# Mixture of experts: first products spread over 32 rounds, every eighth low part on VectorE, rotation tables scaled in the product of the layers

**Profile.** The page is one execution under the profiler, slowest core; times in us unless marked ns, Lnnn a source line. Parts: engine busy times, 40 slices in busy tenths (PEclk is TensorE's granted clock), DMA queues, the critical chain, the costliest instruction groups (busy, mean ns, idle before and its releaser), DMA issues. The chain is left out here.

```text
span 450.6 us, 5720 instructions; the slowest of 8 cores (446.7 to 450.6 us)
## 1 busy us (share of the span) xinstructions
PE 380.7 (84%) x2010; PEld 166.7 (37%) x2010; DVE 272.0 (60%) x505; ACT 235.7 (52%) x505; POOL 164.3 (36%) x159
## 2 busy tenths in 40 slices
PE   3957899999899889699998686995978887969885
PEld 2612232332232232343432241662336642336642
DVE  0495645765664657464987279854867525767422
ACT  2652255363456546468776356423577343586243
POOL 3345019208504400005779427210854301854110
PEclk9976899999999999899999995578998989997888
DMA  7980000000000000197000000000030000120000
GB/s 190 328 267 2 1 1 1 0 1 0 0 1 0 3 0 1 20 299 245 1 1 0 1 0 0 0 1 0 5 68 13 1 0 1 23 60 4 1 0 23
DMA packets 4436, 17.65 MB, mean 39 GB/s; under 512 B 852, under 2 KB 1876, under 8 KB 3416
## 3 DMA queue, kind: packets, MB, share of 16 engines
q1 hardware_dynamic: 4408, 17.29, 13.2%
HBM read 15.19 MB, written 0.26 MB: 34 GB/s over the span
## 5 line engine op out<-in xcount | busy, mean ns | idle before, releaser
L788 DVE TENSOR_REDUCE max_wide<-psum 128x1 f32<-128x512 f32 x64 | 41.1, 684 | 20.0 <-PE psum L472 19.8
L658 ACT ACTIVATE probs<-psum 128x512 f32<-128x512 f32 x64 | 36.6, 593 | 24.2 <-PE psum L503 22.3
L386 POOL TENSOR_TENSOR rot<-turned_halves 128x512 f32<-128x512 f32 x16 | 20.1, 1265 | 76.1 <-DVE turned_halves L781 76.1
L923 POOL TENSOR_TENSOR hidden_parts<-hidden_gated,hidden_parts 128x512 f16<-128x512 f32 x32 | 38.6, 1231 | 24.9 <-ACT hidden_parts L992 24.8
L470 PE MATMUL psum<-angle_hi,rot_hi 128*128 128x512 f16 x64 | 24.1, 418 | 13.3 <-DVE max_wide L788 9.5
L1927 ACT ACTIVATE l_probs<-psum,l_negmax,l_rq 128x128 f32<-128x128 f32 x64 | 28.4, 458 | 11.6 <-DVE l_negmax L2002 7.5
L1070 DVE TENSOR_TENSOR hidden_gated<-hidden,psum 128x512 f32<-128x512 f32 x32 | 21.7, 682 | 11.7 <-PE psum L942 6.8
L1660 POOL TENSOR_TENSOR l_probs<-l_probs,l_prob_inverse 128x256 f32<-128x256 f32 x32 | 19.1, 612 | 21.1 <-DVE l_prob_inverse L2007 21.1
L498 PE MATMUL psum<-rot_hi,angle_hi 128*128 128x512 f16 x64 | 24.9, 390 | 1.6 <-ACT probs L658 1.0
L992 ACT ACTIVATE hidden_parts<-hidden_gated 128x512 f16<-128x512 f32 x32 | 20.0, 629 | 9.2 <-DVE hidden_gated L1070 9.2
L500 PE MATMUL psum<-rot_hi,angle_lo 128*128 128x512 f16 x64 | 24.5, 383 | 0.0
(11 more groups left out here) (330 smaller groups left out, 911.4 us busy)
## 6 DMA issues: line engine op xcount, KB each, us to landing
l_weights<-in_l_weights SPq DMA_DIRECT2D x2, 2075.5 KB, 16.9
keys<-in_keys SPq DMA_DIRECT2D x1, 2048.0 KB, 17.5
values<-in_values SPq DMA_DIRECT2D x1, 2048.0 KB, 23.8
values<-values SPq DMA_DIRECT2D x14, 128.0 KB, 2.3
l_consts<-in_l_consts SPq DMA_DIRECT2D x1, 1104.0 KB, 8.6
w_groups<-in_rel_w SPq DMA_DIRECT2D x1, 1088.0 KB, 8.7
wp_raw<-in_rel_wp SPq DMA_DIRECT2D x1, 1024.0 KB, 11.8
ss_weights<-in_ss_weights SPq DMA_DIRECT2D x1, 812.0 KB
```

The source lines that it names most:

```text
L386: nc.gpsimd.tensor_tensor(rot[:, r], half[:, r % 2, 0], half[:, r % 2, 1], ALU.add).then_inc(rot_ready, 1)
L658: nc.scalar.activation(probs[j % 2][:, 2 * pair + rr], score_ps[rr], ACT.Exp, scale=SCALE).then_inc(exped, 1)
L788: nc.vector.tensor_reduce(max_wide[:, k, pair, rr, 8:9], rough_ps[rr], AX_X, ALU.max).then_inc(maxed, 1)
L923: nc.gpsimd.tensor_tensor(hg_parts[x % (BEHIND + 1)][:, 1], hg[x % BEHIND][:], hg_parts[x % (BEHIND + 1)][:, 0], ALU.subtract).then_inc(lo ...
```

**Timings so far.**

| what | us |
| --- | --- |
| time, median of three runs (lowest) | 455.61 (452.67) |
| the profiled execution's own time | 452.41 |
| its span on the slowest core | 450.6 |
| first gate spread of the rounds starts (L942) | 205.9 |
| last gate spread of the rounds starts (L942) | 249.0 |
| low parts on POOL, first and last start (L923) | 208.2, 251.6 |
| one round early: spread at 213.08, next at 214.59, seven matmuls | 1.51 |
| POOL's idle time ahead of L923, from 205.5 to 254, after its first wait of 19.0 | 5.9 |
| PE's weight load and matmul of the second product waiting for POOL's low part | 10.8 and 2.5 |
| DVE waiting for POOL's low part | 4.9 |

**Task.**

```python
x = layernorm(x + attention(x))
x = layernorm(x + relative_attention_and_experts(x))
x = layernorm(x + state_space(x))
x = layernorm(x + two_local_attention_layers(x))

# experts: 32 of them, hidden size 128, four gates of a token are not zero
h = relu(einsum('bsd,edh->bseh', x2, keys))
moe_out = einsum('bseh,ehd,bse->bsd', h, values, gate)

# a layer of the local attention, per head
q = l2norm(q) * qs
k = l2norm(k) * ksc
q = q * cos * scale + rotate_half(q) * sin * scale
k = k * cos / scale + rotate_half(k) * sin / scale
```

**Modification.** The first products that are not made ahead are spread over all 32 rounds, five in eight rounds, into four PSUM banks in turn in place of two. The second product comes four rounds behind in place of three. The low parts of experts 3, 11, 19 and 27 are written by VectorE, the other 28 by GpSimd. `scale_tables` is gone: the host's constant tables carry the constant factor, and `turn_halves` multiplies by the gain and the table in one instruction.

```diff
@@ -866,7 +866,26 @@
 
 TOP = 4
 
-AHEAD, BEHIND = 12, 3
+AHEAD, BEHIND = 12, 4
+H_BANKS = (6, 7, 0, 1)
+LOW_ON_VECTOR = range(3, NE, 8)
+
+
+def hidden_by(x):
+
+    return min(NE, AHEAD + 5 * (x + 1) // 8)
+
+
+def new_hidden(x):
+
+    return range(hidden_by(x - 1), hidden_by(x))
+
+
+def lows_before(x):
+
+    vector = sum(n in LOW_ON_VECTOR for n in range(x + 1))
+    return x + 1 - vector, vector
+
 
 WARM_PRODUCTS = 2
 
@@ -895,11 +914,11 @@
         hg_parts = [ph.sb(f"hidden_parts{k}", [P, 2, T], F16) for k in range(BEHIND + 1)]
         loaded, set_up, affine, x2_ready, x2_high, x2_low, logits, exped, gate_ready, gate_turned, gate_mid, gate_low, chain = (ph.sem(f"p3_{n}") for n in (
             "loaded", "set_up", "affine", "x2_ready", "x2_high", "x2_low", "logits", "exped", "gate", "gate_turned", "gate_mid", "gate_low", "dve_chain"))
-        h_ready, rectified, spread, gated, high_ready, low_ready, used = (ph.sem(f"p3_{n}") for n in (
-            "h_ready", "rectified", "gates_spread", "gated", "hidden_high", "hidden_low", "hidden_used"))
+        h_ready, rectified, spread, gated, high_ready, pool_low, vector_low, used = (ph.sem(f"p3_{n}") for n in (
+            "h_ready", "rectified", "gates_spread", "gated", "hidden_high", "pool_low", "vector_low", "hidden_used"))
         logit_ps = c.bank[4][:, 0:NT * NE].rearrange("p (j e) -> p j e", j=NT)
         gate_ps = c.bank[5][0:NE, :]
-        h_ps, g_ps, out_ps = c.bank[6:8], c.bank[2:4], halves_of(c.bank[4])
+        h_ps, g_ps, out_ps = [c.bank[b] for b in H_BANKS], c.bank[2:4], halves_of(c.bank[4])
 
         def wide(a):
             return a.to_broadcast([P, NT, NE])
@@ -919,9 +938,10 @@
                 pool.wait_ge(set_up, 1)
                 nc.gpsimd.memset(run_on[:, :, 0:1], 0.0).then_inc(set_up, 1)
                 for x in range(NE):
-                    pool.wait_ge(high_ready, x + 1)
-                    nc.gpsimd.tensor_tensor(hg_parts[x % (BEHIND + 1)][:, 1], hg[x % BEHIND][:], hg_parts[x % (BEHIND + 1)][:, 0],
-                                            ALU.subtract).then_inc(low_ready, 1)
+                    if x not in LOW_ON_VECTOR:
+                        pool.wait_ge(high_ready, x + 1)
+                        nc.gpsimd.tensor_tensor(hg_parts[x % (BEHIND + 1)][:, 1], hg[x % BEHIND][:], hg_parts[x % (BEHIND + 1)][:, 0],
+                                                ALU.subtract).then_inc(pool_low, 1)
 
             @block.tensor
             def _(pe):
@@ -932,9 +952,9 @@
                     return nc.tensor.matmul(to, parts[:, 0, of], by[:, 0], start=False, stop=stop)
 
                 def hidden(x):
-                    if x >= 2:
-                        pe.wait_ge(rectified, x - 1)
-                    multiply(h_ps[x % 2], c.key_parts, slice(P * x, P * x + P), x2_parts, True, True).then_inc(h_ready, 1)
+                    if x >= len(H_BANKS):
+                        pe.wait_ge(rectified, x - len(H_BANKS) + 1)
+                    multiply(h_ps[x % len(H_BANKS)], c.key_parts, slice(P * x, P * x + P), x2_parts, True, True).then_inc(h_ready, 1)
 
                 def spread_gates(x):
                     if x >= 2:
@@ -942,7 +962,10 @@
                     nc.tensor.matmul(g_ps[x % 2], c.pick[:, x], gate_parts[:], start=True, stop=True).then_inc(spread, 1)
 
                 def apply_values(x):
-                    pe.wait_ge(low_ready, x + 1)
+                    if x in LOW_ON_VECTOR:
+                        pe.wait_ge(vector_low, lows_before(x)[1])
+                    else:
+                        pe.wait_ge(pool_low, lows_before(x)[0])
                     multiply(c.bank[4], c.value_parts, slice(P * x, P * x + P), hg_parts[x % (BEHIND + 1)], x == 0, x == NE - 1).then_inc(used, 1)
 
                 norm.tensor(pe, NORM_LN2, resid)
@@ -970,8 +993,8 @@
                 for x in range(NE + BEHIND):
                     if x < NE:
                         spread_gates(x)
-                    if x + AHEAD < NE:
-                        hidden(x + AHEAD)
+                    for n in new_hidden(x):
+                        hidden(n)
                     if x >= BEHIND:
                         apply_values(x - BEHIND)
                 norm.tensor(pe, NORM_FFN0, resid)
@@ -982,7 +1005,7 @@
                     act.wait_ge(h_ready, x + 1)
                     if x >= AHEAD + 2:
                         act.wait_ge(gated, x - AHEAD - 1)
-                    nc.scalar.activation(h[x % (AHEAD + 2)][:], h_ps[x % 2], ACT.Relu,
+                    nc.scalar.activation(h[x % (AHEAD + 2)][:], h_ps[x % len(H_BANKS)], ACT.Relu,
                                          scale=HIDDEN_SCALE / (WEIGHT_SCALE * X2_SCALE)).then_inc(rectified, 1)
 
                 def narrow(x):
@@ -1002,8 +1025,8 @@
                         nc.scalar.activation(gate_parts[NE:2 * NE, :], mid[:], ACT.Copy).then_inc(gate_mid, 1)
                     rectify(x)
                 for x in range(NE):
-                    if x + AHEAD < NE:
-                        rectify(x + AHEAD)
+                    for n in new_hidden(x):
+                        rectify(n)
                     narrow(x)
                     if x in SPLIT_BESIDE:
                         l, n = divmod(SPLIT_BESIDE.index(x), L_PIECES)
@@ -1061,13 +1084,17 @@
 
                 for x in range(NE):
 
-                    if x in (8, 16):
-                        c.local[x // 16].scale_tables(dve, c.local_consts)
                     dve.wait_ge(rectified, x + 1)
                     dve.wait_ge(spread, x + 1)
                     if x >= BEHIND:
-                        dve.wait_ge(low_ready, x - BEHIND + 1)
+                        for low, n in zip((pool_low, vector_low), lows_before(x - BEHIND)):
+                            if n:
+                                dve.wait_ge(low, n)
                     nc.vector.tensor_tensor(hg[x % BEHIND][:], h[x % (AHEAD + 2)][:], g_ps[x % 2], ALU.mult).then_inc(gated, 1)
+                    if x - 1 in LOW_ON_VECTOR:
+                        dve.wait_ge(high_ready, x)
+                        nc.vector.tensor_tensor(hg_parts[(x - 1) % (BEHIND + 1)][:, 1], hg[(x - 1) % BEHIND][:],
+                                                hg_parts[(x - 1) % (BEHIND + 1)][:, 0], ALU.subtract).then_inc(vector_low, 1)
                     if x - 2 in SPLIT_BESIDE:
                         l, n = divmod(SPLIT_BESIDE.index(x - 2), L_PIECES)
                         c.local[l].low(dve, n)
@@ -1506,12 +1533,10 @@
         self.whole, self.o = self.take(L_SPLIT), self.take(NT * P, NT)
         self.w1, self.w2, self.vec = self.take(2 * HID), self.take(3 * P, 3), self.take(13)
         assert self.at == L_COLS
-        self.tab = c.sb(f"l_tab{l}", [P, 4, T])
 
         room = c.local[0].whole.bitcast(F16) if l else c.sb("l_split0", [P, 2 * L_SPLIT], F16)[:]
         self.parts = room.rearrange("p (k n) -> p k n", k=2)
-        self.here, self.tables_done, self.split_high, self.split_low = (c.sem(f"l_{n}{l}") for n in (
-            "here", "tables_done", "split_high", "split_low"))
+        self.here, self.split_high, self.split_low = (c.sem(f"l_{n}{l}") for n in ("here", "split_high", "split_low"))
 
     def take(self, n, q=None):
         part = self.all[:, self.at:self.at + n]
@@ -1540,13 +1565,6 @@
         cols = slice(T * n, T * n + T)
         self.nc.vector.scalar_tensor_tensor(out=self.parts[:, 1, cols], in0=self.whole[:, cols], scalar=WEIGHT_SCALE,
                                             in1=self.parts[:, 0, cols], op0=ALU.mult, op1=ALU.subtract).then_inc(self.split_low, 1)
-
-    def scale_tables(self, dve, consts):
-        dve.wait_ge(self.here, 16)
-        dve.wait_ge(consts.here, 32)
-        for k in range(4):
-            self.nc.vector.tensor_scalar(self.tab[:, k], consts.tables[:, k], self.vec[:, k:k + 1], (8.0 if k < 2 else 1.0) * NORM_SCALE ** 0.5 / QKV_SCALE,
-                                         ALU.mult, ALU.mult).then_inc(self.tables_done, 1)
 
 
 class LocalConstants:
@@ -1980,9 +1998,11 @@
                                 dve.wait_ge(k_summed, NT * l + mm + 1)
                             else:
                                 dve.wait_ge(q_summed, NT * l + mm + 1)
-                        nc.vector.tensor_tensor(th[i % TH][:, 1], bank[2 * (i % 2) + 1], w.tab[:, 2 * q + 1], ALU.mult)
+                        nc.vector.scalar_tensor_tensor(out=th[i % TH][:, 1], in0=bank[2 * (i % 2) + 1], scalar=w.vec[:, 2 * q + 1:2 * q + 2],
+                                                       in1=consts.tables[:, 2 * q + 1], op0=ALU.mult, op1=ALU.mult)
                         dve.wait_ge(squared, 2 * NT * l + i + 1)
-                        nc.vector.tensor_tensor(th[i % TH][:, 0], bank[2 * (i % 2)], w.tab[:, 2 * q], ALU.mult).then_inc(halves, 1)
+                        nc.vector.scalar_tensor_tensor(out=th[i % TH][:, 0], in0=bank[2 * (i % 2)], scalar=w.vec[:, 2 * q:2 * q + 1],
```

(6 more changed lines are left out.)

**Outcome.** The kernel now needs 1.6% less time.

The time fell from 455.61 to 446.33 us (medians). The ratio is 0.9844, with a 95% interval from 0.9812 to 0.9876; it leaves out runs in which one die was held at a lower clock, so it is not the quotient of the medians. At a time before of about 453 us it is a gain of 7.1 us. In the profiled executions the slowest core went from 450.6 to 443.6 us.

What follows compares the result with a forecast made beforehand. TensorE, then GpSimd, were taken to bound the experts' rounds; levelling them gains 3.7 us (43.1 to 39.4), with tail and layers' product cost unchanged. From undisturbed 452.4 to 455.6 us it predicted 450.0 us, range 446.0 to 455.5.

Steps and rivals of the forecast that it cites:

- The rounds: Experts' stage, first to last gate spread: about 1.27 us a round, 39.4 us in place of 43.1.
- The levelling of TensorE's and GpSimd's limits: Experts' rounds: TensorE paces early, GpSimd later; levelled, no engine needs over about 1.2 us a round, against 1.39.
- the four low parts on VectorE: Experts' rounds: VectorE takes four low parts, about 3 us, and loses 6.3 us of table scaling.
- The tail: After the last gate spread: some 4.2 us, stays, as the last expert's low part is still GpSimd's.
- in the layers the product with the gain should cost what the plain one costs ... what follows only moves forward: Layers: product with the gain costs 688 ns like the plain one; work after the rounds only starts earlier.
- The rival of the prediction: Layers: product with a gain takes 881 ns, not 688, 32 times, adding 6 us: 456 us; no separate chance given.

Runs made afterwards that it cites:

- the experts' part of the change alone: Kernel before with the change's experts' rounds only; tables still scaled ahead in rounds 8 and 16, layers' product plain: 451.15 us, ratio 0.9983 (0.9952 to 1.0015).

**Why the prediction was right in the rounds and wrong in the layers.**

The time came out at 446.33 us, inside the range of 446.0 to 455.5, but the gain is about 7.1 us (5.6 to 8.5 by the interval) and not 3.7. About half of it came from a place where none was forecast, so that the time still fell into the range, by 0.3 us, is in part luck.

**The main cause.** Two gains of about equal size add up: 3.8 us in the experts' stage and 4.0 us in the two layers of the local attention, by medians over the cores (span 449.1 to 441.0 us). The first was forecast, the second was not. In the layers VectorE's small product `l_negmax`, which ScalarE's exponentials wait for, is no longer held behind an operation of GpSimd: it takes 0.16 in place of 1.26 us, and the first layer 64.0 in place of 66.6 us. With nothing changed but a wait that sends GpSimd's operation behind `l_negmax`, the kernel before came to 63.8 and 69.7 us in the layers, from 66.6 and 71.4, at a ratio of 0.9914 (0.9868 to 0.9959). With the whole change but the longer product of the layers, the hold was back on all cores, and the ratio was 0.9894 (0.9835 to 0.9953). How the 7.1 us of the slowest core divide cannot be told closer from times, since these intervals overlap with that of the change.

**How a delay of 1.1 us becomes 2.6.** Most of it goes through TensorE's clock. Over 58 us of the first layer the mean granted clock was 0.94 before, on seven of eight cores, and 0.97 after the change on six. The two others kept 0.94 without the hold at the first `l_negmax`, and 66.6 us. Over the cores of all kernels run, the layer at 0.94 takes 66.3 to 67.3 us with that hold and 65.8 to 66.6 without, and at 0.96 or 0.97, met only without it, 63.6 to 64.8 us. So the hold by itself is worth under 1 us there, and about 2 us go with the clock.

**The rounds: 39.4 us forecast, 39.5 measured, from 43.1.** The levelling of TensorE's and GpSimd's limits came as argued. The ground under it had a mis-sized term: the four low parts on VectorE, put at about 3 us, took 5.6 us (1404 ns each), as they too read two SBUF tensors beside GpSimd. With all low parts on GpSimd the rounds took 38.3 us. So in the rounds this part of the change costs 1.2 us, and spreading the first products and dropping the scaling bring more than the sum shows. The two help more together than apart: from 43.1 us, the experts' part of the change alone left 41.8 us and leaving out the table scaling alone 41.6 us, which is 2.8 us taken together; both at once, with the layers' product as before, left 39.5 us, a gain of 3.6.

**The tail: said to stay, at some 4.2 us, but it grew, from 3.8 to 4.8 us** (last gate spread to last second product, start to start; to its last matmul 4.2 and 5.3). Every kernel with the second product four rounds behind the spreads has 4.7 to 4.9, every one with three 3.8; spreads now run further ahead, and the last second product comes later behind them.

**Ahead of the rounds: not in the sum, 9.7 to 8.4 us.** Every kernel with the experts' part has 8.4 us here, every one without it 9.7. By the code, the four banks are the only part that touches the twelve first products made ahead, since TensorE then waits for the ReLU four products back and not two; they were not tried by themselves.

**The step that failed: "in the layers the product with the gain should cost what the plain one costs ... what follows only moves forward".** The product took 748 ns and not 688. The rival of the prediction saw that it could cost more (881 ns) and from it a loss of 6 us. Both took a longer product for a loss. Two such products delay GpSimd's next sum by some 0.1 us against VectorE's maxima, and the order of two instructions changed with that: `l_negmax` came 0.03 us behind GpSimd's product before and 0.09 us ahead of it after. With the form of the product alone changed in the kernel before, the first layer fell to 64.1 us, and the ratio was 0.9961 (0.9928 to 0.9995). No part of the change aimed at this order; that it came out well is luck.

**What stays open.** What decides TensorE's clock is not isolated by any run. Between the experts and the first layer the kernels took 57.1 to 59.5 us on the median, with the same work: 55.6 us on cores with a mean granted clock of 0.80 to 0.82 in this stage, 59.0 us and more at 0.71 to 0.74. This took back 1.3 to 1.6 us from two partial kernels, the experts' part alone and the scaling out alone. The second layer varies in the same way: with the longer product alone it stayed at 72.4 us, with a clock of 0.87 to 0.90 on six cores, and after the change it takes 72.4 us at 0.89 (two cores) and 68.2 to 70.0 us at 0.95 or above (five).

**What to carry to other kernels.**

Where VectorE and GpSimd work side by side, look for VectorE instructions with two inputs in SBUF that last far longer than their size asks for: the hold counts as busy time of VectorE (1.26 us for `l_negmax`) and not as a wait of it. If one stands on the critical path, order it ahead of GpSimd's operation with a wait; that cost GpSimd 0.2 us here, and the whole kernel took about 4 us less (ratio 0.9914). Before a stage's gain is put down to one instruction, compare cores with the same granted clock. Before a piece of GpSimd's work is handed to VectorE to unload it, count what it costs beside GpSimd's reads of SBUF: 1404 ns a low part here, and longer rounds than without the help.

**What was not expected of the hardware.**

- A product of 128 x 4 elements took 1.26 us in place of 0.16, because it was issued 0.03 us behind a GpSimd operation of 1.26 us; where its tensor, or one of two, is in PSUM, VectorE was not held (the maxima stay at 0.69 us, the gate products at 680 ns).
- A product of a PSUM tensor, a gain for each partition and an SBUF table of 512 columns takes 748 ns, the one without the gain 688 ns.
- A product held for 1.1 us, and a second for 0.5 us, went with a first layer 2.6 us longer. Most of that is TensorE's clock: a mean granted clock of 0.94 in place of 0.97 over 58 us of the layer.
